# A LayerNorm moved behind the block loop, and a softmax reciprocal computed on GpSimd and ScalarE instead of VectorE

## The chip, the cores and the metric

One Trainium2 chip (trn2), eight NeuronCores. Each core works on one of eight sequences of 2048 tokens by 1024 features, with no exchange between cores. The metric is the device time in microseconds (us) of the slowest core.

## What is computed

Each sequence goes through a recurrent attention layer (RWKV) and then through two layers of local attention with a gated feed-forward net, each in a sandwich of LayerNorms and residuals. Cut to what matters:

```python
x = x + _layernorm(_L0_attn_ref(_layernorm(x), ...))      # RWKV: k, v, r products, scan over time, output product
x = x + _layernorm(_L0_ffn_ref(_layernorm(x), ...))       # two layers of the following
# _L0_ffn_ref, one layer:
q, k, v = split(shift_token(x) @ wqkv)                    # 8 heads of 64
q, k = rotary_xpos(l2norm(q) * qs, l2norm(k) * ksc)
sim = where(mask, -max, einsum(q, k))                     # windows of 512, looking one window back
attn = softmax(sim)
x = x + (attn @ v) @ wo
h = layernorm(shift_token(x)) @ w1 + b1
x = x + (a * gelu(g)) @ w2 + b2
```

The LayerNorm that the change moves is the inner `_layernorm(x)` of the second line, between the RWKV part and the two layers. The reciprocal that it moves is the division in `softmax(sim)`.

## The kernel before

The program is a list of instructions for each engine, in the order in which the Python code adds them, with explicit semaphore waits. `p.add("v", ...)` appends to VectorE (DVE), "s" to ScalarE (ACT), "g" to GpSimd (POOL), "pe" to TensorE, and `p.dma("y", ...)` to the queue of SyncE. Every engine works through its list in order. On DVE, ACT and POOL each instruction also waits for the one before it on the same engine to end. `p.tok(engine)` is a token that is reached when all that was added so far for this engine has ended.

**Front.** The sequence is loaded and transposed into XF, 128 partitions (features) by 8 chunks by 2048 tokens. The RWKV part then goes over 8 blocks of 256 tokens in a software pipeline of ten turns (L888). A turn has, in this order: LN1, mixing and the k and v products of block it (`emit_ln1_mixk_kwave`, L544); the scan over two halves of block it-1 (`emit_slot`, L411); the moves of k and v out of PSUM and the r product of block it; the output product, its LayerNorm (LN2) and the residual addition of block it-2 (`emit_wo_ln2`, L702). Behind LN2, still for block it-2, stands LN3 (`emit_ln3`, L809), whose result goes to the DRAM tensor ysp. A LayerNorm here is: squares on ACT (L815), two sums over features as products with a column of ones on TensorE (L820, L829), three operations on a row of 256 on DVE (L836 to L843), Ln and Exp on ACT for the inverse root (L849, L853), two products that spread the rows over 128 partitions (L857, L861), and eight subtractions and eight multiplications on DVE (L867, L872). LN1 has the same parts at L555 to L616, LN2 at L738 to L797. After the loop XF is stored to the DRAM tensor xsp (L904), and the first attention layer starts when this store, the last ysp store and all engines are done (`t_front`, L905, used as `gate`, L956). That gate releases the weight loads on POOL's queue (L958).

**Attention.** Each of the two layers goes over four blocks of 512 tokens. In each, after the q, k and v products, 32 steps (8 heads by 4 groups of 128 queries) run in a loop (L1299), 256 in all. A turn it of the loop adds: the scores of step it on TensorE (`emit_scores`); for step it-1 the negated row maxima on DVE (L1207, L1211, L1215), the exponentials with row sums on ACT (L1219 and L1223, into PRB and two columns of RRF), and then the normalisation (`emit_vnorm`): addition of the two sums (L1236), reciprocal (L1239), scaling of the 128x640 probabilities (L1242), all on DVE; for step it-2 five transposes on TensorE (L1251) and their copy by ACT (L1264); for step it-3 the product with v (L1279) and its copy by DVE (L1291). Scores of step it wait for the exponentials of step it-2.

**Feed-forward.** A LayerNorm, 22 pairs of products with Gelu and the closing product, again over blocks of 512 tokens.

Of the kernel before, what the change touches and what calls it, by code (L numbers as in the profile page):

```python
# [10 lines left out]
AF = mybir.ActivationFunctionType  # L11
# [196 lines left out]
def build(nc, stage):  # L208
# [34 lines left out]
    with es:  # L243
# [25 lines left out]
        def smw(nm):  # L269
            o, w = SMALL_OFF[nm]  # L270
            return SMW[:, o:o + w]
# [47 lines left out]
        with rwkv_scope as rs:  # L319
# [54 lines left out]
            def fill(dst, val):  # L374
                def f(e, dst=dst, val=val):
# [10 lines left out]
                  "t_gb": None, "t_vnum2": None, "t_y0": None,  # L386
                  "t_ln3pe": None, "t_ln3v": None,
# [156 lines left out]
            def emit_ln1_mixk_kwave(b):  # L544
# [7 lines left out]
                if ST["t_ln3pe"] is not None:  # L552
                    ws.append(ST["t_ln3pe"])
# [103 lines left out]
                wv_mx = [ST["t_y0"]] if ST["t_y0"] is not None else []  # L657
                ST["t_vw"] = mixwave(WV, "tmv", XKv, 4, None, mx_wait=wv_mx)
# [43 lines left out]
            def emit_wo_ln2(bb):  # L702
# [103 lines left out]
                if stage >= 2:  # L806
                    emit_ln3(bb, xfb)

            def emit_ln3(bb, xfb):  # L809
                col = bb * TB  # L810
                m3row = RRF[0:1, 1024:1024 + TB]
                r3row = RRF[0:1, 1280:1280 + TB]
                s3row = RRF[0:1, 1536 + 12:1536 + 12 + TB]
                def sqr3(e, xfb=xfb):
                    return e.activation(XKk[:], xfb, AF.Square)  # L815
                p.add("s", sqr3, inc=True, waits=[ST["t_ln2v"]])
                t_x2 = p.tok("s")
                for c in range(CH):
                    def m0(e, c=c, xfb=xfb):
                        return e.matmul(PBS[0][0:1, 0:TB], cbf("ones1"),  # L820
                                        xfb[:, c, :], start=(c == 0),
                                        stop=(c == CH - 1))
                    w = []
                    if c == 0:
                        w = [ST["t_ln2v"], ST["t_revs"]]
                    p.add("pe", m0, waits=w)
                for c in range(CH):
                    def m1(e, c=c):
                        return e.matmul(PBS[1][0:1, 0:TB], cbf("ones1"),  # L829
                                        XKk[:, c, :], start=(c == 0),  # L830
                                        stop=(c == CH - 1))
                    p.add("pe", m1, inc=(c == CH - 1),
                          waits=([t_x2] if c == 0 else ()))
                t_st3 = p.tok("pe")
                def r1(e):
                    return e.tensor_scalar(m3row, PBS[0][0:1, 0:TB],  # L836
                                           1.0 / D, None, ALU.mult)
                p.add("v", r1, waits=[t_st3])
                def r2(e):
                    return e.tensor_tensor(s3row, m3row, m3row, ALU.mult)  # L840
                p.add("v", r2)
                def r3(e):
                    return e.scalar_tensor_tensor(s3row, PBS[1][0:1, 0:TB],  # L843
                                                  1.0 / D, s3row, ALU.mult,
                                                  ALU.subtract)
                p.add("v", r3, inc=True)
                t_var = p.tok("v")
                def r4(e):
                    return e.activation(s3row, s3row, AF.Ln,  # L849
                                        bias=smw("eps")[0:1, :])  # L850
                p.add("s", r4, waits=[t_var])
                def r6(e):
                    return e.activation(r3row, s3row, AF.Exp, scale=-0.5)  # L853
                p.add("s", r6, inc=True)
                t_rows3 = p.tok("s")
                def b1(e):
                    return e.matmul(PBS[0][:, 0:TB], c32("ones", 0, 1),  # L857
                                    m3row, start=True, stop=True)
                p.add("pe", b1, waits=[t_rows3])
                def b2(e):  # L860
                    return e.matmul(PBS[1][:, 0:TB], c32("ones", 0, 1),  # L861
                                    r3row, start=True, stop=True)
                p.add("pe", b2, inc=True)
                t_bc3 = p.tok("pe")
                for c in range(CH):
                    def a1(e, c=c, xfb=xfb):
                        return e.tensor_tensor(XC[:, c, :], xfb[:, c, :],  # L867
                                               PBS[0][:, 0:TB], ALU.subtract)
                    p.add("v", a1, waits=([t_bc3] if c == 0 else ()))
                for c in range(CH):  # L870
                    def a2(e, c=c):
                        return e.tensor_tensor(XKv[:, c, :], XC[:, c, :],  # L872
                                               PBS[1][:, 0:TB], ALU.mult)
                    w = []
                    if c == 0:
                        w = [ST["t_vw"]]
                        if ST["t_y0"] is not None:
                            w.append(ST["t_y0"])
                    p.add("v", a2, waits=w)
                t_ap3 = p.tok("v")  # L880
                ST["t_y0"] = p.dma("y", "ysp0",
                                   ysp_h[:, :, col:col + TB], XKv[:],
                                   waits=[t_ap3])
                ST["t_ln3pe"] = t_bc3
                ST["t_ln3v"] = t_ap3
# [18 lines left out]
            t_xsp = p.dma("y", "xsp", xsp_h, XF[:], waits=[t_rwkv_done])  # L904
            t_front = [t_xsp, p.tok("v"), p.tok("s"), p.tok("pe")]  # L905
            t_y0 = ST["t_y0"]
# [18 lines left out]
        def emit_layer(l, t_prev_writes, t_front, t_gate_prev):  # L925
# [60 lines left out]
            for fb in range(NF):  # L986
# [901 lines left out]
```

How the kernel before makes its waits and increments, by code:

```python
            def body(e):  # L191
                for fn, inc, waits in self.items[eng_name]:
                    for sem, val in waits:
                        e.wait_ge(sem, val)
                    instr = fn(e)
                    if inc is True:
                        instr.then_inc(self.sem[eng_name], 1)
                    elif isinstance(inc, tuple) and inc[0] == "dma":
                        instr.then_inc(self.dsem[inc[1]], 16)
```

## Time and profile before

| | us |
|---|---|
| timed runs, median of 2 | 5548.21 (5535.59 to 5560.83) |
| the profiled execution's own time | 5352.63 |
| its span on the slowest core (core 5) | 5351.1 |
| spans of the eight cores | 5319.6 to 5351.1 |
| TensorE busy | 2853.4 (53%) |
| VectorE busy | 2131.0 (40%) |
| ScalarE busy | 1064.0 (20%) |
| GpSimd busy | 38.3 (1%), 46 instructions |

The profile's page gives the busy time of each engine, then the span in 40 slices with the granted TensorE clock, the DMA queues, the chain of work that ended last, and the costliest groups of instructions. A group's row has the line, the engine, the operation, what it writes and reads, the shapes and the count, then busy time and mean duration, then how long the engine had been idle just before these instructions and what ended most of that idle time. The profiled execution is shorter than the median of the timed runs by 196 us; what is read from the trace belongs to the profiled execution.

### The profile page before, as it was taken

How to read it: one execution, taken by the hardware profiler on the slowest of the kernel's cores; microseconds unless marked ns; L12 is line 12 of the kernel's file. 1: busy time of each engine (PE TensorE's matmuls, PEld its weight loads, DVE VectorE, ACT ScalarE, POOL GpSimd, SP SyncE). 2: the span in 40 equal slices, each digit the busy share in tenths (PEclk: the TensorE clock that was granted, in tenths of full speed). 3: DMA queues.
4: the chain of work that ended last, by engine and by line, in shares of the span. 5: the costliest groups of instructions: out<-in, count | busy, mean ns of one | idle time of the engine just before them, and what ended most of it. 6: DMA issues, size and time to landing. Idle time of an engine off the chain costs nothing.

```text
span 5351.1 us, 43509 instructions; the slowest of 8 cores (5319.6 to 5351.1 us)
## 1 busy us (share of the span) xinstructions
PE 2853.4 (53%) x12752; PEld 1343.4 (25%) x12752; DVE 2131.0 (40%) x4565; ACT 1064.0 (20%) x2053; POOL 38.3 (1%) x46
## 2 busy tenths in 40 slices
PE   2323233322256555566666873655655666668732
PEld 2222122211122222222222331222222222223311
DVE  3566665566142434333322231424343333222334
ACT  0322222222031222223111110322222231111100
POOL 0000000000000000000000000000000000000000
PEclk9666666565555656565878987555565658789865
DMA  6000000000401000000900003000000008000012
GB/s 100 0 1 4 4 4 5 4 4 4 103 1 32 1 32 1 31 1 1 153 16 16 16 1 76 1 32 1 32 1 32 0 6 148 16 16 14 3 55 79
DMA packets 92664, 140.22 MB, mean 26 GB/s; under 512 B 2064, under 2 KB 57616, under 8 KB 92304
## 3 DMA queue, kind: packets, MB, share of 16 engines
q0 software_dynamic: 30176, 61.32, 7.2%
q1 hardware_dynamic: 62256, 76.12, 4.5%
q8 instruction: 107, 1.75, 0.1%
q14 instruction: 125, 1.02, 0.1%
HBM read 156.81 MB, written 33.55 MB: 36 GB/s over the span
## 4 chain that ended last, share of the span: by engine, by line
PE 36%; DVE 35%; ACT 9%; issue 9%; DMA 4%; another core or an unknown queue 3%; DVEq 2%; ACTq 0%; SPq 0%; POOL 0%; POOLq 0%
PE pb_l L1578 6%; PE pa_l L1048 5%; PE pa_l L1317 4%; ACT PRB_l L1219 4%; DVE RRF L1207 3%; PE pba_l L1528 3%; PE pbg_l L1542 3%; PE pb_l L1542 3%; PE pb_l L1528 3%; DMA YB<-ysp 2%; DVE PRB_l L1242 2%; DVEq L194 2%; PE pb L640 2%; DVE RRF L1211 1%
## 5 line engine op out<-in xcount | busy, mean ns | idle before, releaser
L1163 PE MATMUL pa_l<-KR_l,QH_l 64*128 64x512 bf16 x256 | 149.0, 582 | 428.7 <-ACT PRB_l L1223 401.6
L1578 PE MATMUL pb_l<-HACT_l,W2P_l 128*128 128x512 bf16 x1408 | 319.8, 390 | 42.5 <-DVE YB L1594 29.1
L1219 ACT ACTIVATE PRB_l<-pa_l,RRF 128x512 bf16<-128x512 f32 x256 | 176.2, 688 | 749.3 <-DVE RRF L1215 749.3
L640 PE MATMUL pb<-XKk,WR 128*128 128x256 bf16 x512 | 72.2, 314 | 380.4 <-ACT KF L675 380.4
L1528 PE MATMUL pba_l<-HB_l,W1I_l 128*128 128x512 bf16 x704 | 179.2, 401 | 153.5 <-DVE HB_l L1505 153.5
L1317 PE MATMUL pa_l<-OH_l,WOF_l 64*128 64x512 bf16 x512 | 220.9, 627 | 32.3 <-DVE YB L1331 27.1
L1064 ACT ACTIVATE SQB_l<-pa_l 128x512 bf16<-128x512 f32 x64 | 38.2, 598 | 891.6 <-PE pa_l L1048 887.2
L1251 PE MATMUL pbf_l<-CBF,PRB_l 128*128 128x128 bf16 x1280 | 188.2, 313 | 47.5 <-DVE PRB_l L1242 47.5
L1236 DVE TENSOR_TENSOR RRF<-RRF 128x1 f32<-128x1 f32 x256 | 40.8, 159 | 426.8 <-ACT PRB_l L1223 426.8
L1023 PE MATMUL pa_l<-WQKV_l,HQ_l 128*128 128x512 bf16 x256 | 73.9, 460 | 256.3 <-DMA MSK_l<-cstbf 146.5
L1578 PEld LDWEIGHTS pb_l<-HACT_l,W2P_l 128*128 128x128 bf16 x1408 | 139.9, 100 | 222.4 <-issue 67.9
L1207 DVE TENSOR_REDUCE RRF<-pa_l 128x1 f32<-128x512 f32 x256 | 177.2, 692 | 41.5 <-PE pa_l L1188 15.8
L1279 PE MATMUL bsa_l<-PTB_l,VR_l 128*64 128x128 bf16 x1280 | 189.1, 311 | 4.8 <-DVE OH_l L1291 4.8
L1264 ACT ACTIVATE PTB_l<-pbf_l 128x640 bf16<-128x640 bf16 x256 | 180.3, 704 | 34.7 <-PE pbf_l L1251 11.6
L1594 DVE SCALAR_TENSOR_TENSOR YB<-pb_l,SMW,YB 128x512 bf16<-128x512 f32 x64 | 48.0, 750 | 330.6 <-PE pb_l L1578 325.2
L1048 PE MATMUL pa_l<-HQ_l,WQSW_l 128*128 128x512 bf16 x512 | 153.3, 473 | 35.9 <-DVE QA_l L1070 35.9
L1048 PE MATMUL pa_l<-HQ_l,WQKV_l 128*128 128x512 bf16 x512 | 137.6, 436 | 56.9 <-DVE VR_l L1035 28.6
L1542 PE MATMUL pbg_l<-HB_l,W1I_l 128*128 128x512 bf16 x704 | 167.3, 380 | 0.0
L1542 PE MATMUL pb_l<-HB_l,W1I_l 128*128 128x512 bf16 x704 | 166.3, 379 | 0.0
L1528 PE MATMUL pb_l<-HB_l,W1I_l 128*128 128x512 bf16 x704 | 166.3, 379 | 0.0
L640 PEld LDWEIGHTS pb<-XKk,WR 128*128 128x128 bf16 x512 | 56.8, 112 | 395.7 <-issue 382.4
L1177 PE MATMUL pa_l<-MSK_l,CBF 128*128 128x512 bf16 x256 | 156.0, 609 | 0.0
(223 smaller groups left out, 4492.1 us busy)
## 6 DMA issues: line engine op xcount, KB each, us to landing
W1I_l<-w1i POOLq DMA_DIRECT2D x10, 2048.0 KB, 44.8
YB<-ysp SPq DMA_DIRECT2D x16, 1024.0 KB, 8.9
ysp<-YB SPq DMA_DIRECT2D x16, 1024.0 KB, 5.8
W2P_l<-w2p POOLq DMA_DIRECT2D x10, 1024.0 KB, 89.6
RT_l<-rot SPq DMA_DIRECT2D x8, 1024.0 KB, 10.2
out<-OT SPq DMA_DIRECT2D x16, 512.0 KB, 2.6
WQKV_l<-wqkv POOLq DMA_DIRECT2D x2, 3072.0 KB, 31.5
XTOK<-x POOLq DMA_DIRECT2D x1, 4096.0 KB, 31.5
```

The costliest lines, as they stand in the source:

```text
L640: return e.matmul(pslot(bank0, oc), W[:, kc, oc * 128:oc * 128 + 128], dst[:, kc, :], start=(kc == 0), stop=(kc == CH - 1))
L1048: return e.matmul(PA[oc][:], W_[:, kc, cols[0] + oc * 128: cols[0] + oc * 128 + 128], HQ[:, kc, :], start=(kc == 0), stop=(kc == CH - 1))
L1177: return e.matmul(sA[:, 0:512], cbf("ident"), mA, start=False, stop=True)
L1207: return e.reduce_max(nmA, sA[:, 0:512], axis=AX.X, negate=True)
L1219: return e.activation(PRB[:, par, 0:512], sA[:, 0:512], AF.Exp, bias=nm, accum_out=s1c)
L1251: return e.transpose(PBF2[par][:, kk * 128:kk * 128 + 128], PRB[:, par, kk * 128:kk * 128 + 128], cbf("ident"))
L1264: return e.activation(PTB[:, par, :], PBF2[par][:], AF.Copy)
L1279: return e.matmul(BSA[0:64, 0:128], VR[:, qc + kk, h * 64:h * 64 + 64], PTB[:, par, kk * 128:kk * 128 + 128], start=(kk == 0), stop=(kk == 4))
L1317: return e.matmul(PA[oc4][:], WOF[0:64, kc, oc * 128:oc * 128 + 128], OH[0:64, kc, :], start=(kc == 0), stop=(kc == CH - 1))
L1528: return e.matmul(bA[:], W1I[:, kc, (2 * j) * 128:(2 * j) * 128 + 128], HB[:, kc, :], start=(kc == 0), stop=(kc == CH - 1))
L1542: return e.matmul(bG[:], W1I[:, kc, (2 * j + 1) * 128: (2 * j + 1) * 128 + 128], HB[:, kc, :], start=(kc == 0), stop=(kc == CH - 1))
L1578: return e.matmul(PB_[oc4][:], W2P[:, j, oc * 128:oc * 128 + 128], HACT[:, j, :], start=(j == 0), stop=(j == NJ - 1))
```

## The change

The change does two things.

It takes LN3 out of `emit_wo_ln2` and deletes `emit_ln3`. A new loop over the 8 blocks stands after the RWKV loop, behind the store of XF to xsp. It has the same operations in the same shapes. The sums and the spread rows are in the PSUM banks 6 and 7 instead of 0 and 1, and the rows in the scratch of the other LayerNorms. In this loop the squares of a block wait for the sums of the block before, and the first sum of a block waits for the last multiplication of the block before. The waits of LN1 and of the v mixing on LN3 go away.

In `emit_vnorm` the addition of the two row sums goes to POOL, the reciprocal is replaced by Ln and then Exp with scale -1 on ACT, and the scaling on DVE waits for ACT.

```diff
@@ emit_ln1_mixk_kwave
                 ws = [s0_ev[2 * b + 1], ST["t_ln2v"]]
-                if ST["t_ln3pe"] is not None:
-                    ws.append(ST["t_ln3pe"])
...
-                wv_mx = [ST["t_y0"]] if ST["t_y0"] is not None else []
-                ST["t_vw"] = mixwave(WV, "tmv", XKv, 4, None, mx_wait=wv_mx)
+                ST["t_vw"] = mixwave(WV, "tmv", XKv, 4, None)
@@ emit_wo_ln2
                 ST["t_ln2v"] = p.tok("v")
-                if stage >= 2:
-                    emit_ln3(bb, xfb)
@@ after the loop
             t_xsp = p.dma("y", "xsp", xsp_h, XF[:], waits=[t_rwkv_done])
+            t_y0 = None
+            v_apply = ST["t_ln2v"]
+            t_st3 = None
+            t_ap3 = None
+            if stage >= 2:
+                for b in range(NB):
+                    col = b * TB
+                    xfb = XF[:, :, col:col + TB]
+                    ws3 = [v_apply] if b == 0 else [t_st3]
+                    def sqr3(e, xfb=xfb):
+                        return e.activation(XKk[:], xfb, AF.Square)
+                    p.add("s", sqr3, inc=True, waits=ws3)
+                    t_x2 = p.tok("s")
+                    for c in range(CH):
+                        def m0(e, c=c, xfb=xfb):
+                            return e.matmul(PBS[6][0:1, 0:TB], cbf("ones1"),
+                                            xfb[:, c, :], start=(c == 0),
+                                            stop=(c == CH - 1))
+                        w = []
+                        if b == 0 and c == 0:
+                            w = [v_apply, ST["t_aevs"]]
+                        elif c == 0:
+                            w = [t_ap3]
+                        p.add("pe", m0, waits=w)
...
+                        w = []
+                        if c == 0 and t_y0 is not None:
+                            w.append(t_y0)
+                        p.add("v", a2, waits=w)
+                    t_ap3 = p.tok("v")
+                    t_y0 = p.dma("y", "ysp0",
+                                 ysp_h[:, :, col:col + TB], XKv[:],
+                                 waits=[t_ap3])
             t_front = [t_xsp, p.tok("v"), p.tok("s"), p.tok("pe")]
-            t_y0 = ST["t_y0"]
@@ emit_vnorm
                     def vn1(e, s1c=s1c, s2c=s2c):
                         return e.tensor_tensor(s1c, s1c, s2c, ALU.add)
-                    p.add("v", vn1, waits=[st_ex[it]])
-                    def vn2(e, s1c=s1c):
-                        return e.reciprocal(s1c, s1c)
-                    p.add("v", vn2)
+                    p.add("g", vn1, inc=True, waits=[st_ex[it]])
+                    t_g1 = p.tok("g")
+                    def vr1(e, s1c=s1c):
+                        return e.activation(s1c, s1c, AF.Ln)
+                    p.add("s", vr1, waits=[t_g1])
+                    def vr2(e, s1c=s1c):
+                        return e.activation(s1c, s1c, AF.Exp, scale=-1.0)
+                    p.add("s", vr2, inc=True)
+                    t_rc = p.tok("s")
                     def vn3(e, s1c=s1c, par=par):
                         return e.tensor_scalar(PRB[:, par, :], PRB[:, par, :],
                                                s1c, None, ALU.mult)
-                    p.add("v", vn3)
+                    p.add("v", vn3, waits=[t_rc])
                     st_pn[it] = p.tok("v")
```

## Rows read from the trace of the kernel before

**Rows 1.** Spans of the cores: the longest, us and mean granted TensorE clock.

```profile
core 5: 5351.1 us, clock 0.665
```

**Rows 2.** Busy time by stretch: from:to, length, PE, PEld, DVE, ACT, POOL, PEclk.

```profile
300.00:1340.00 1040.00, 305.62 (x1940) 219.90 (x1941) 642.89 (x1261) 248.98 (x356) 0.00 (x0) 0.61 0.01 4
...
1520.00:1663.00 143.00, 86.13 (x442) 42.96 (x441) 67.19 (x222) 62.22 (x160) 0.00 (x0) 0.50 0.00 1
```

**Rows 3.** The page's costliest groups, attention steps.

```profile
L1219 ACT ACTIVATE PRB_l<-pa_l,RRF 128x512 bf16<-128x512 f32 x256 | 176.2, 688 | 749.3 <-DVE RRF L1215 749.3
...
L1236 DVE TENSOR_TENSOR RRF<-RRF 128x1 f32<-128x1 f32 x256 | 40.8, 159 | 426.8 <-ACT PRB_l L1223 426.8
```

**Rows 4.** Timeline of one attention step: start, duration, engine, line, operation, [idle before].

```profile
1560.98 0.20 ACT L1223 ACTIVATION_READ_ACCUMULATOR PRB_l<-pa_l,RRF 128x1 f32 x1
1561.27 0.70 ACT L1264 ACTIVATE PTB_l<-pbf_l 128x640 bf16<-128x640 bf16 x1
...
1561.34 0.16 DVE L1236 TENSOR_TENSOR RRF<-RRF 128x1 f32<-128x1 f32 x1 [1.66 <-ACT PRB_l L1223]
...
1561.88 0.39 DVE L1242 TENSOR_SCALAR PRB_l<-PRB_l,RRF 128x640 bf16<-128x640 bf16 x1
...
1563.94 0.16 DVE L1215 TENSOR_TENSOR RRF<-RRF 128x1 f32<-128x1 f32 x1
1564.26 0.69 ACT L1219 ACTIVATE PRB_l<-pa_l,RRF 128x512 bf16<-128x512 f32 x1 [2.29 <-DVE RRF L1215]
...
1565.76 0.16 DVE L1236 TENSOR_TENSOR RRF<-RRF 128x1 f32<-128x1 f32 x1 [1.65 <-ACT PRB_l L1223]
```

**Rows 5.** Groups of POOL instructions: busy us, mean ns.

```profile
L178 POOL DMA_DIRECT2D W1I_l<-w1i x12 | 10.5, 909 | 2333.1 <-DMA VR_l<-VR_l 2333.1
...
L973 POOL MEMSET KR_l<- 128x2048 bf16 x2 | 3.7, 1828 | 0.0
...
L1873 POOL MEMSET const-float32-0.0<- 128x1 f32 x1 | 0.1, 98 | 0.5 <-issue 0.5
```

**Rows 6.** Timeline of ACT: the instruction with the fewest columns.

```profile
2563.51 0.22 ACT L1429 ACTIVATE SQ_l<-YLC 128x4 bf16<-128x4 bf16 x1
```

**Rows 7.** Timeline of DVE in the front: around LN3 of blocks 4, 5 and 7.

```profile
861.47 3.06 DVE L802 TENSOR_TENSOR XF<-XF,XKk 128x256 bf16<-128x256 bf16 x8
868.78 0.41 DVE L836 TENSOR_SCALAR RRF<-pb 1x256 f32<-1x256 f32 x1 [4.25 <-PE pb L829]
...
887.71 4.10 DVE L611 TENSOR_TENSOR XC<-XF,pb 128x256 f32<-128x256 bf16 x8 [3.81 <-PE pb L605]
...
1194.92 0.17 DVE L419 SCALAR_TENSOR_TENSOR M<-SMW,M 128x8 f32<-128x8 f32 x1
...
1336.00 3.06 DVE L802 TENSOR_TENSOR XF<-XF,XKk 128x256 bf16<-128x256 bf16 x8
...
1352.48 4.10 DVE L872 TENSOR_TENSOR XKv<-XC,pb 128x256 bf16<-128x256 f32 x8
...
1373.45 0.17 DVE L980 TENSOR_SCALAR YLC<-SMW 128x8 bf16<-128x8 f32 x1 [16.88 <-DMA xsp<-XF]
```

**Rows 8.** Timeline of TensorE at the sums of LN3 and LN1.

```profile
864.79 1.86 PE L820 MATMUL pb<-XF,CBF 128*1 128x256 bf16 x8 [11.90 <-DVE XF L802]
866.74 1.86 PE L829 MATMUL pb<-XKk,CBF 128*1 128x256 bf16 x8
...
873.51 1.87 PE L560 MATMUL pb<-XF,CBF 128*1 128x256 bf16 x8
```

**Rows 9.** DMA issues from 1300 to 1440: KB, us from issue to landing.

```profile
ysp<-XKv SPq DMA_DIRECT2D x1, 512.0 KB, 4.5
```

**Rows 10.** Table loads on ACT, the group at Tanh: busy us, mean ns.

```profile
L688 ACT ACT_TABLE_LOAD x8 | 10.3, 1283 | 74.8 <-PE pb L640 74.8
```

**Rows 11.** Timeline of ACT: Ln and Exp of LN1.

```profile
884.33 0.51 ACT L593 ACTIVATE RRF<-RRF,SMW 1x256 f32<-1x256 f32 x1 [8.68 <-DVE RRF L587]
884.93 0.42 ACT L597 ACTIVATE RRF<-RRF 1x256 f32<-1x256 f32 x1
```

More of the change, by code:

```diff
@@ L385, in build @@
             ST = {"pend": None, "sg": 0, "t_exps": None, "t_vnum": None,
-                  "t_gb": None, "t_vnum2": None, "t_y0": None,
-                  "t_ln3pe": None, "t_ln3v": None,
+                  "t_gb": None, "t_vnum2": None,
                   "t_vwk": None, "t_vwk_s1": None, "t_wkvr_done": None,
@@ L805, in emit_wo_ln2 @@
                 ST["t_ln2v"] = p.tok("v")
-                if stage >= 2:
-                    emit_ln3(bb, xfb)
[L809 to L885, printed above, removed]
@@ L904, in build, with m1, r1, r2 @@
             t_xsp = p.dma("y", "xsp", xsp_h, XF[:], waits=[t_rwkv_done])
+            t_y0 = None
[22 more added lines that the diff above has]
+                        p.add("pe", m0, waits=w)
+                    for c in range(CH):
+                        def m1(e, c=c):
+                            return e.matmul(PBS[7][0:1, 0:TB], cbf("ones1"),
+                                            XKk[:, c, :], start=(c == 0),
+                                            stop=(c == CH - 1))
+                        p.add("pe", m1, inc=(c == CH - 1),
+                              waits=([t_x2] if c == 0 else ()))
+                    t_st3 = p.tok("pe")
+                    def r1(e):
+                        return e.tensor_scalar(murow, PBS[6][0:1, 0:TB],
+                                               1.0 / D, None, ALU.mult)
+                    p.add("v", r1, waits=[t_st3])
+                    def r2(e):
+                        return e.tensor_tensor(scrap, murow, murow, ALU.mult)
+                    p.add("v", r2)
+                    def r3(e):
+                        return e.scalar_tensor_tensor(sdrow, PBS[7][0:1, 0:TB],
+                                                      1.0 / D, scrap, ALU.mult,
+                                                      ALU.subtract)
+                    p.add("v", r3, inc=True)
+                    t_var = p.tok("v")
+                    def r4(e):
+                        return e.activation(sdrow, sdrow, AF.Ln,
+                                            bias=smw("eps")[0:1, :])
+                    p.add("s", r4, waits=[t_var])
+                    def r6(e):
+                        return e.activation(rstdrow, sdrow, AF.Exp, scale=-0.5)
+                    p.add("s", r6, inc=True)
+                    t_rows3 = p.tok("s")
+                    def b1(e):
+                        return e.matmul(PBS[6][:, 0:TB], c32("ones", 0, 1),
+                                        murow, start=True, stop=True)
+                    p.add("pe", b1, waits=[t_rows3])
+                    def b2(e):
+                        return e.matmul(PBS[7][:, 0:TB], c32("ones", 0, 1),
+                                        rstdrow, start=True, stop=True)
+                    p.add("pe", b2, inc=True)
+                    t_bc3 = p.tok("pe")
+                    for c in range(CH):
+                        def a1(e, c=c, xfb=xfb):
+                            return e.tensor_tensor(XC[:, c, :], xfb[:, c, :],
+                                                   PBS[6][:, 0:TB],
+                                                   ALU.subtract)
+                        p.add("v", a1, waits=([t_bc3] if c == 0 else ()))
+                    for c in range(CH):
+                        def a2(e, c=c):
+                            return e.tensor_tensor(XKv[:, c, :], XC[:, c, :],
+                                                   PBS[7][:, 0:TB], ALU.mult)
+                        w = []
[6 more added lines that the diff above has]
+                                 waits=[t_ap3])
```

## The prediction, made before the changed kernel ran

> **What bounds the kernel now.** I read the cores first: core 5 has the longest span, 5351.1 us, at a mean granted clock of 0.665 [rows 1], inside a profiled execution of 5352.6 us, and the other cores lie within 32 us of it. Every sum below is made on that execution. The two timed runs lie near 5548.2 us, 196 us above it; I add my differences to the median too and name both results.
>
> Then the stretches [rows 2]. In the front loop (300 to 1340) VectorE (DVE) is busy 643 of 1040 us and TensorE 306. In an attention stretch (1520 to 1663) no engine is above 86 of 143 us, TensorE has its lower clock (granted 0.50, 1.2 GHz), and GpSimd (POOL) does nothing. So neither stage is bound by one full engine. The groups of instructions tell why for attention [rows 3]: the 256 rows of the exponential at L1219 had waited 749.3 us for DVE, and the 256 of the DVE add at L1236 had waited 426.8 us for ScalarE (ACT). They wait for each other in turn.
>
> The timeline of one step of that loop shows the ring [rows 4]. ACT finishes L1223 at 1561.18. DVE starts the add L1236 at 1561.34, then the reciprocal L1239, and the scaling L1242 at 1561.88; the copy L1291 and the next step's maxima follow, the last of them, L1215, ending at 1564.10. ACT takes up the next exponential at 1564.26 and ends L1223 0.16 us before the next L1236, at 1565.76. The period is 4.42 us. DVE works in program order and everything between L1236 and L1215 stands in one row, so whatever delays L1242 delays the ring by the same amount. The other ACT work (the copy L1264, 0.70 us) and all of TensorE fit inside: L1264 would need to end only by the next L1219, 2.3 us after its own end.
>
> **Part 1, the softmax normalisation (256 steps).** Before, from the end of L1223 to the start of the scaling: 1561.18 to 1561.88, 0.70 us. After, the same interval is a chain over three engines:
> - handoff ACT to POOL: no row shows it. ACT to DVE and DVE to ACT both take 0.16 us [rows 4]; I take that.
> - the add on POOL, 128x1: no row. Nearest rows: POOL's memset of 128x1 takes 0.098 us, that of 128x2048 takes 1.83 [rows 5], and the same add on DVE takes 0.159 [rows 3]. The two memsets differ by 1.73 us over 2047 columns, so one column costs next to nothing, and the question is the fixed cost of an instruction that reads two operands. I take the add on DVE plus the memset's fixed cost, 0.26 us. Ends: 0.10 below (a POOL instruction with nothing to read), and above 0.91, the dearest of POOL's repeated DMA issues [rows 5], the only rows in which its software does more than fill; 1.83 is the outermost.
> - handoff POOL to ACT: 0.16.
> - Ln and Exp on 128x1: the ACT row with the fewest columns is the Square of 128x4 at 0.22 us [rows 6]. Two of these with the 0.09 between ACT neighbours (1561.18 to 1561.27, [rows 4]): 0.53.
> - handoff ACT to DVE: 0.16.
>
> Sum 0.16 + 0.26 + 0.16 + 0.53 + 0.16 = 1.27 us, against 0.70: 0.57 us more each step, 256 x 0.57 = **+146 us**. The add and the reciprocal leave DVE (0.54 us start to start), but DVE only waits in that time. With the ends of the POOL add: 0.41 to 1.22 us a step, +105 to +312 us; with 1.83, +548. Queued behind the new waits: on DVE L1242, L1291 and the next maxima (in the ring, counted); on ACT the copy L1264, which would start 0.09 and end 0.79 us after the second small activation, while the next L1219 starts 0.16 + 2.38 us after it (1561.88 to 1564.26): 1.75 us to spare. TensorE's second product waits for L1264 but its result is taken by L1291 one step later, so nothing is late there. Behind POOL's adds stand only the next stage's weight loads, which wait for the end of attention anyhow.
>
> The Trainium skill (GPSIMD Engine Reference, section Elementwise — side-by-side cycle accounting) speaks against this move: an add there goes through two software dispatch hops against DVE's one, and DVE stays the rule for elementwise work. Its figures for 2048 columns (4497 ns in all, 2.6 cycles per element at 1.2 GHz) leave about 60 ns of fixed cost; by that estimate the step grows by 0.37 us and the part costs 95 us. No row here has a two-input POOL instruction.
>
> **Part 2, the third LayerNorm (LN3).** In the loop it stands between the end of the residual add L802 and the next DVE work [rows 7]. For a block with another LayerNorm behind it: L802 ends at 864.53, L836 starts at 868.78, three row operations and the applies follow, then LN1's row operations, and LN1's apply L611 starts at 887.71. That is 23.18 us. But LN1's sums were cheap only because LN3's applies covered them: TensorE ran L560 from 873.51 on [rows 8], under LN3's applies. Without LN3 LN1 has to show its own sums: 4.25 (as L836's wait) + 1.45 (three row operations of 0.41 with the gaps as between neighbours) + 3.81 (L611's wait) = 9.51 us. Saved: 13.67 us, for blocks 0 to 4: 68.4. Blocks 5 and 6 are followed by DVE work that needs nothing new (L419 at 1194.92 starts without a wait), so the whole of LN3 is saved, 17.6 us each by the last block (below): 35.2. Taken out of the loop: 103.6 us.
>
> After the loop, the last L802 ends at 1339.06. Before, one LN3 followed (DVE done at 1356.58), then the store of xsp, whose end DVE awaits 16.88 us until 1373.45 [rows 7]. Now eight LN3 blocks follow one another: the first sum of a block waits for the applies of the block before, so they do not overlap, and only the Square runs ahead. That gains nothing: in the old loop already L829, which needs the Square, follows L820 without a wait [rows 8]. Each block costs 1339.06 to 1356.58 plus 0.1, 17.6 us; eight cost 140.9. The xsp store now lies beside them, and only the last ysp store, 4.5 us [rows 9], is left at the end. So the gate of the next stage opens at 1339.06 + 140.9 + 4.6 = 1484.6 instead of 1373.45: +111.1, against 103.6 saved. Net **+7 us**. If a block's sums could be hidden too it would be 7 x 4.25 = 30 less (-23); the waits written in the change exclude it. The removed waits on t_y0 and t_ln3pe held nothing that DVE waited for.
>
> **Sum.** 146 + 7 = +153 us. On the profiled execution: 5352.6 + 153 = 5506. On the median of the runs: 5548.2 + 153 = 5701 us, which I give. About 2% (111 us here) is what a measurement of this kernel can tell from no change.
>
> **Rivals.**
> - POOL is dear: its add with the dispatch costs 0.9 us or more. For: it runs by software, a DMA issue takes it 0.91 us [rows 5]. Against: a bare memset takes 0.098. At 0.91: 312 + 7, 5867 us; at 1.83, 6103.
> - Cheap handoffs: the add at 0.10 and the three handoffs at 0.10 instead of 0.16 (neighbours on one engine are 0.09 apart, [rows 4]): 0.93 - 0.70 = 0.23 us a step, 59 + 7 = +66, 5614 us, no change that can be told. Against: both directions between ACT and DVE show 0.16.
> - Table loads: if Ln and Exp of the same step need different tables, two loads of 1.283 us stand in each step, 256 x 2.57 = 657 us more: 6358. Against: Ln L593 and Exp L597 follow one another 0.09 us apart with no load between them [rows 11]; the loads stand where Tanh (L688, [rows 10]) or Gelu comes in and where Ln follows one of these. The Trainium skill (ScalarE: Activation LUTs, section Table sets: the hidden batching unit) would price a load at about 2.7 us; the trace has 1.283, and I use that.
> - Faster: the chain on POOL and ACT is hidden and only DVE's relief counts. The place is DVE's queue between L1215 and L1242: it would need work that does not wait, and would decide if more than 0.57 us of ready DVE work stood ahead of L1242. Then -256 x 0.54 + 7 = -131, 5417 us. Against: DVE sat idle 1.66 us before L1236 in every step, and its order is fixed; L1291 stands behind L1242, not ahead.
> - LN3 was covered in the loop and its removal returns nothing: +146 + 111 = +257, 5805 us. Against: DVE's row from L836 to L549 has no other work in its gaps.
>
> **How the numbers follow.** Forecast 0.70; POOL dear 0.10; table loads 0.03; LN3 not returned 0.05; cheap handoffs 0.08; faster 0.04. Slower by over 2%: 0.70 + 0.10 + 0.03 + 0.05 = 0.88, of which I move 0.03 to "same", since the lowest end of the forecast (0.10 for the add, +112) touches the bound: 0.85. Same 0.11, faster 0.04. The range runs from the cheap handoffs, 5614, rounded to 5610, to the dear POOL add at 0.91, 5867, rounded to 5870; it leaves out the faster case, the table loads and the far end of POOL, under 2 in 10 together.
>
> **What the profile would show.** Step period of attention 4.99 us instead of 4.42, with DVE's wait before L1242's successor about 2.8 us (1.66 + 1.27 - 0.16, the add and reciprocal gone) and released by ACT's second small activation; POOL with 256 adds of 0.1 to 0.4 us; no new table loads. The front loop's iterations 13.7 us shorter, then eight blocks of 17.6 us with nothing overlapping them, and the gate about 7 us later than before. I would be wrong if the POOL row or the gaps around it are several tenths of a microsecond longer, if a table load stands in the steps, or if the loop's iterations shrink by less than 13 us.

## The result, and the profile after

| | before | after |
|---|---|---|
| profiled execution, us | 5352.6 | 5489.9 |
| span of the slowest core, us | 5351.1 | 5488.4 |
| median of all timed runs, us | 5498.4 (10 runs) | 5581.5 (13 runs) |
| ratio of the undisturbed runs | 1 | 1.0266 (95% interval 1.0183 to 1.0348) |

The change makes the kernel about 2.7% slower; no change (1) lies outside the interval, but the interval begins below 2%, so the runs do not settle whether the loss is over 2%. In some executions one half of the chip runs at a lower clock and takes longer; the ratio leaves those out, and the medians of all runs do not, which is why these differ less. The profiled executions differ by 137 us.

The page of the kernel after, first the busy times, then the groups of the attention step (line, engine, operation, out<-in, count, busy us, mean ns, idle before and its releaser):

```profile
PE 2894.5 (53%) x12752; PEld 1348.0 (25%) x12752; DVE 2048.6 (37%) x4053; ACT 1170.3 (21%) x2565; POOL 87.9 (2%) x302
...
L1242 DVE TENSOR_SCALAR PRB_l<-PRB_l,RRF 128x640 bf16<-128x640 bf16 x256 | 98.9, 386 | 695.2 <-ACT RRF L1238 695.2
...
L1214 ACT ACTIVATE PRB_l<-pa_l,RRF 128x512 bf16<-128x512 f32 x256 | 176.5, 689 | 612.7 <-DVE RRF L1210 612.7
```

VectorE has 82 us less to do and the kernel is 137 us longer. The wait for the exponentials, 426.8 us before the add in [rows 3], is now a wait of 695.2 us before the scaling, for ScalarE's second small activation (L1238). That is 268 us more waiting, against some 139 us (256 x 0.54, work with its gaps) that left VectorE: 129 us.

One step on the timeline (start, duration, engine, line), which answers to [rows 4]:

```profile
1580.09 0.19 ACT L1218 ACTIVATION_READ_ACCUMULATOR PRB_l<-pa_l,RRF 128x1 f32 x1
...
1580.49 0.19 POOL L1231 TENSOR_TENSOR RRF<-RRF 128x1 f32<-128x1 f32 x1 [4.74 <-ACT PRB_l L1218]
1580.83 0.20 ACT L1235 ACTIVATE RRF<-RRF 128x1 f32<-128x1 f32 x1 [0.54 <-POOL RRF L1231]
...
1581.12 0.20 ACT L1238 ACTIVATE RRF<-RRF 128x1 f32<-128x1 f32 x1
1581.42 0.71 ACT L1264 ACTIVATE PTB_l<-pbf_l 128x640 bf16<-128x640 bf16 x1
...
1581.50 0.39 DVE L1242 TENSOR_SCALAR PRB_l<-PRB_l,RRF 128x640 bf16<-128x640 bf16 x1 [2.70 <-ACT RRF L1238]
...
1583.88 0.69 ACT L1214 ACTIVATE PRB_l<-pa_l,RRF 128x512 bf16<-128x512 f32 x1 [1.75 <-DVE RRF L1210]
...
1585.41 0.19 POOL L1231 TENSOR_TENSOR RRF<-RRF 128x1 f32<-128x1 f32 x1 [4.74 <-ACT PRB_l L1218]
```

From 1580.49 to 1585.41 the period is 4.92 us; it was 4.42. Part by part, from the end of the exponentials (1580.28) to the scaling (1581.50): handoff 0.21, add 0.19, handoff 0.15, Ln, gap and Exp 0.49, handoff 0.18. That makes 1.22 us where it was 0.70.

The front, on the timeline of VectorE and TensorE, first the last block of the loop, then the second block of the new pass and the gate, which answer to [rows 7, 8]:

```profile
1234.29 2.27 DVE L798 TENSOR_TENSOR XF<-XF,XKk 128x256 bf16<-128x256 bf16 x6 [0.46 <-DVE XF L798]
1240.81 0.41 DVE L854 TENSOR_SCALAR RRF<-pb 1x256 f32<-1x256 f32 x1 [4.25 <-PE pb L847]
...
1254.22 1.87 PE L836 MATMUL pb<-XF,CBF 128*1 128x256 bf16 x8 [8.62 <-DVE XKv L891]
1255.88 1.91 PE L847 MATMUL pb<-XKk,CBF 128*1 128x256 bf16 x8
1257.97 0.41 DVE L854 TENSOR_SCALAR RRF<-pb 1x256 f32<-1x256 f32 x1 [3.90 <-PE pb L847]
...
1377.71 0.17 DVE L975 TENSOR_SCALAR YLC<-SMW 128x8 bf16<-128x8 f32 x1 [4.07 <-DMA ysp<-XKv]
```

The loop ends at 1236.56 instead of 1339.06, 102.5 us earlier. The eight blocks follow one another at 17.16 us (1240.81 to 1257.97), and the gate opens at 1377.71 instead of 1373.45: 4.3 us later. The first product of the attention layer starts at 1432.1 instead of 1430.7, since the weight loads behind the gate took 54.4 us here and 57.2 there. These are two different cores, 1 and 5; the medians of the gate over the eight cores are 1372.2 before and 1377.7 after, 5.5 us later.

Where the 137 us are, by the start times of three lines in the two traces (the scaling L1242, the output product L1317, the first product L1023 or L1018):

| stretch, us | before, core 5 | after, core 1 | longer by | longer by, mean of the eight cores |
|---|---|---|---|---|
| up to the first attention product | 1430.7 | 1432.1 | 1.4 | 6.7 |
| steps: first scaling of a block to its output product, eight blocks | 1128.3 | 1254.8 | 126.5 | 125.6 |
| between two blocks of a layer: output product to the next first scaling, six times | 839.4 | 850.6 | 11.2 | 10.9 |
| everything else | 1952.7 | 1950.8 | -1.9 | 1.3 |

So the steps hold nearly all of it (157.2 us in the first block against 141.1). Some 11 us more stand in the stretches between the blocks, which the prediction did not count.

### The profile page after: what moved, and what is told of

It is laid out like the page before. It is cut to its first block, busy times and chain, and to the rows that moved or that the text cites. A ratio compares the mean times of both kernels' runs of the same rounds, so it can differ in the third digit from the quotient of the medians.

```text
span 5488.4 us, 44508 instructions; the slowest of 8 cores (5462.3 to 5488.4 us)
## 1 busy us (share of the span) xinstructions
PE 2894.5 (53%) x12752; PEld 1348.0 (25%) x12752; DVE 2048.6 (37%) x4053; ACT 1170.3 (21%) x2565; POOL 87.9 (2%) x302
## 3 DMA queue, kind: packets, MB, share of 16 engines
q8 instruction: 107, 1.75, 0.1%
## 4 chain that ended last, share of the span: by engine, by line
PE 42%; DVE 31%; ACT 10%; issue 7%; DMA 4%; another core or an unknown queue 3%; DVEq 1%; ACTq 0%; SPq 0%; POOL 0%; POOLq 0%
PE pb_l L1578 6%; PE pa_l L1043 5%; PE pa_l L1317 4%; ACT PRB_l L1214 4%; DVE RRF L1202 3%; PE pba_l L1528 3%; PE pbg_l L1542 3%; PE pb_l L1542 3%; PE pb_l L1528 3%; PE pa_l L1158 2%; DMA YB<-ysp 2%; PE pa_l L1172 2%; ACT PRB_l L1218 2%; PE pb L637 2%
## 5 line engine op out<-in xcount | busy, mean ns | idle before, releaser
L1242 DVE TENSOR_SCALAR PRB_l<-PRB_l,RRF 128x640 bf16<-128x640 bf16 x256 | 98.9, 386 | 695.2 <-ACT RRF L1238 695.2
L1317 PE MATMUL pa_l<-OH_l,WOF_l 64*128 64x512 bf16 x512 | 220.9, 627 | 32.3 <-DVE YB L1331 27.1
L1251 PE MATMUL pbf_l<-CBF,PRB_l 128*128 128x128 bf16 x1280 | 177.1, 303 | 95.9 <-ACT PTB_l L1264 72.7
L1018 PE MATMUL pa_l<-WQKV_l,HQ_l 128*128 128x512 bf16 x256 | 74.3, 462 | 246.4 <-DMA MSK_l<-cstbf 131.3
L1264 ACT ACTIVATE PTB_l<-pbf_l 128x640 bf16<-128x640 bf16 x256 | 180.6, 705 | 31.5 <-PE pbf_l L1251 7.3
L1158 PEld LDWEIGHTS pa_l<-KR_l,QH_l 64*128 64x128 bf16 x256 | 26.1, 102 | 531.9 <-issue 530.9
```

The source lines that it names most:

```text
L1158: return e.matmul(sA[:, 0:512], QH[pq:pq + 64, tcp, w0:w0 + 128], KR[pq:pq + 64, tcp, w0:w0 + 512], start=True, stop=False)
L1264: return e.activation(PTB[:, par, :], PBF2[par][:], AF.Copy)
L1317: return e.matmul(PA[oc4][:], WOF[0:64, kc, oc * 128:oc * 128 + 128], OH[0:64, kc, :], start=(kc == 0), stop=(kc == CH - 1))
```

## The experiments

The ratios compare with the kernel before, run on the same chip beside each experiment. Spans are of single profiled executions, and they are also set against the two above, which were run apart; the cores of one execution differ by up to 32 us, so small differences are read from the steps. A period is read from one step of the first attention block, a gate is the start of the first VectorE instruction of the attention layer. "The steps" are the eight stretches of the table above, on the mean of the eight cores: 1127.5 us before, 1253.1 in the changed kernel.

### The softmax part alone

```diff
 kernel before, with emit_vnorm of the changed kernel; LN3 in the loop
```

> LN3 stays in the block loop as before; only the softmax normalisation is the changed one (add on GpSimd, Ln and Exp on ScalarE). Theory (the ring grows by the handoffs): step period of attention 4.92 us instead of 4.42, 256 x 0.50 = +128 us, span about 5480, ratio to before 1.024; the gate of the first attention layer opens at 1373.5 us as before. Rival (the moved LayerNorm carries part of the loss): clearly under 1.02, with the rest in the run that moves LN3 alone.

The period is 4.92 us and the gate opens at 1373.6. The span of the slowest core is 5492.0 us, 141 us above before and 4 above the changed kernel. The group of the scaling has the same wait as in the changed kernel:

```profile
L1247 DVE TENSOR_SCALAR PRB_l<-PRB_l,RRF x256: 385/386/388, 1520.4 to 4513.6; 128x640 bf16<-128x640 bf16 x128
...
  ACT RRF L1243: 697.8, 256
```

(The view by line: durations minimum, median and maximum in ns, first and last start; below it, how long the engine was idle until what released it, in us and times.) The steps take 1257.9 us, 130 more than before, and the stretches between the blocks 12.9 more. So the softmax part carries the whole loss, most of the 11 us between the blocks included. The timed runs gave no ratio; this rests on the profiled executions.

### LN3 alone

```diff
 changed kernel, with emit_vnorm as before (add, reciprocal, scaling on "v")
```

> LN3 stands behind the loop; the softmax normalisation is that of before. Theory (what leaves the loop comes back behind it): gate at 1377.7 us instead of 1373.5, step period 4.42, span within 8 us of before, ratio 1.000 to 1.002. Rival (LN3 was covered in the loop): +111 us less 0, ratio 1.02. Rival (the store of xsp beside the pass gives a gain): ratio under 0.998.

The ratio is 1.0008 (0.9961 to 1.0056). The period is 4.41 us.

```profile
1340.82 1.86 PE L836 MATMUL pb<-XF,CBF 128*1 128x256 bf16 x8 [8.62 <-DVE XKv L891]
1342.48 1.91 PE L847 MATMUL pb<-XKk,CBF 128*1 128x256 bf16 x8
...
1378.91 0.17 DVE L975 TENSOR_SCALAR YLC<-SMW 128x8 bf16<-128x8 f32 x1 [3.92 <-DMA ysp<-XKv]
```

The gate is at 1378.9, 1.2 later than expected and 5.5 after before's. The steps take 1127.9 us, as before, and the stretches between the blocks 4.2 more. What leaves the loop comes back behind it, and the rival that LN3 had been covered in the loop (+111 us, 1.02) is out. The rival of a gain (under 0.998) is not excluded by the ratio, whose interval reaches below it; the later gate speaks against it.

### The add back on VectorE, Ln and Exp left on ScalarE

```diff
-                    p.add("g", vn1, inc=True, waits=[st_ex[it]])
-                    t_g1 = p.tok("g")
+                    p.add("v", vn1, waits=[st_ex[it]])
+                    t_g1 = p.tok("v")
```

> As the changed kernel, but the add of the two sums goes back to VectorE; Ln and Exp stay on ScalarE. Theory (each station and each handoff costs its own time, GpSimd is not special): from the end of L1218 to the scaling 0.16 + 0.16 + 0.16 + 0.20 + 0.09 + 0.20 + 0.18 = 1.15 us instead of 1.22, period 4.85, 18 us less than the changed kernel. Rival (GpSimd is the cause): most of the 0.50 us goes away, period 4.5.

```profile
1590.44 0.16 DVE L1231 TENSOR_TENSOR RRF<-RRF 128x1 f32<-128x1 f32 x1 [1.65 <-ACT PRB_l L1218]
1590.75 0.20 ACT L1235 ACTIVATE RRF<-RRF 128x1 f32<-128x1 f32 x1 [0.48 <-DVE RRF L1231]
1591.04 0.20 ACT L1238 ACTIVATE RRF<-RRF 128x1 f32<-128x1 f32 x1
...
1591.42 0.39 DVE L1242 TENSOR_SCALAR PRB_l<-PRB_l,RRF 128x640 bf16<-128x640 bf16 x1 [0.82 <-ACT RRF L1238]
...
1595.30 0.16 DVE L1231 TENSOR_TENSOR RRF<-RRF 128x1 f32<-128x1 f32 x1 [1.65 <-ACT PRB_l L1218]
```

The period is 4.86 us and the slowest core's span 5467.6, 21 us under the changed kernel (18 expected). The steps take 1234.2 us, 18.9 less. With Ln and Exp on ScalarE, GpSimd in place of VectorE accounts for only 0.06 us of the 0.50. The trip to ScalarE and back is the rest: from the add's end to the scaling it is 0.82 us (1590.60 to 1591.42) against 0.38 before (1561.50 to 1561.88). Of these 0.44 us, 0.33 are the two activations with their gap (0.49) in place of one reciprocal (0.16), and 0.11 are two handoffs (0.15, 0.18) in place of two gaps between neighbours (0.11 each).

### The reciprocal back on VectorE, the add left on GpSimd

```diff
-                    p.add("s", vr1, waits=[t_g1])
-                    p.add("s", vr2, inc=True)
-                    t_rc = p.tok("s")
+                    p.add("v", vn2, waits=[t_g1])     # e.reciprocal(s1c, s1c)
+                    t_rc = p.tok("v")
```

> As the changed kernel, but with the reciprocal on VectorE; only the add is on GpSimd. Theory: 0.21 + 0.19 + 0.15 + 0.16 + 0.11 = 0.82 us instead of 0.70 in before, period 4.54, 30 us above the kernel that moves LN3 alone, 100 us below the changed kernel. Rival (GpSimd is the cause): period above 4.8.

```profile
1593.18 0.19 POOL L1231 TENSOR_TENSOR RRF<-RRF 128x1 f32<-128x1 f32 x1 [4.42 <-ACT PRB_l L1218]
1593.55 0.16 DVE L1235 RECIPROCAL RRF<-RRF 128x1 f32<-128x1 f32 x1 [2.05 <-POOL RRF L1231]
1593.88 0.39 DVE L1239 TENSOR_SCALAR PRB_l<-PRB_l,RRF 128x640 bf16<-128x640 bf16 x1 [0.18 <-DVE RRF L1235]
```

The period is 4.61 us (maxima at 1590.15 and 1594.76), 0.07 more than expected, and the span 5405.1, 45 us above the run that moves LN3 alone (30 expected) and 83 below the changed kernel (100 expected). The steps take 1176.3 us, 48 more than with LN3 alone. So the add on GpSimd costs 0.19 us a step (4.61 against 4.42) where the reciprocal stays on VectorE, and only 0.06 where the next instruction is on another engine anyway. The direction holds, the sum was 0.07 short: the scaling starts 0.17 us after the reciprocal's end (1593.71 to 1593.88) where neighbours in [rows 4] were 0.11 apart. Here the scaling is written with a wait on the reciprocal beside the one that every VectorE instruction has on its neighbour; in the code of before it had that one alone. That this costs the 0.06 is argued, not shown. The reciprocal's start, 0.18 after GpSimd's end, is 0.03 above the 0.15 I had taken.

### A second add on GpSimd

```diff
+                    p.add("g", vn0, inc=True, waits=[st_ex[it]])   # s1c + s2c into a spare column
-                    p.add("g", vn1, inc=True, waits=[st_ex[it]])
+                    p.add("g", vn1, inc=True)
```

> The changed kernel with one more 128x1 add on GpSimd ahead of the one there, into a spare column. Theory (the chain is in the ring to its full length): 0.19 + 0.10 = 0.29 us more a step, period 5.21, 74 us more than the changed kernel. Rival (there is slack between the engines): less than 0.1 us a step.

```profile
1591.82 0.19 POOL L1234 TENSOR_TENSOR RRF<-RRF 128x1 f32<-128x1 f32 x1 [4.73 <-ACT PRB_l L1218]
1592.15 0.19 POOL L1231 TENSOR_TENSOR RRF<-RRF 128x1 f32<-128x1 f32 x1
```

The adds start 0.33 us apart and the period grows by exactly that, from 4.92 to 5.25 (exponentials at 1590.29 and 1595.54), 84 us over 256 steps. There is no slack between the engines. I had expected 0.29 with the 0.10 gap of other neighbours; two neighbours on GpSimd are 0.14 apart. The spans of cores 4 to 7 are 80 us above the same cores of the changed kernel on the mean; cores 0 to 3 had a lower clock (0.650 to 0.655) and are not compared.

### The kernel before, with the normalisation one turn later

```diff
                     if 1 <= it <= n_its:
                         emit_vmex(it - 1, sc_tok[it - 1])
-                        emit_vnorm(it - 1)
-                    if 2 <= it <= n_its + 1:
-                        emit_tp(it - 2)
...
+                    if 2 <= it <= n_its + 1:
+                        emit_vnorm(it - 2)
+                    if 3 <= it <= n_its + 2:
+                        emit_tp(it - 3)
```

with three buffers for PRB and its columns, and the product with v another turn later.

> The kernel before, with the normalisation one turn later: in turn it VectorE takes the maxima of step it-1 first and then adds, inverts and scales step it-2, whose exponentials ended a turn ago (three buffers for the probabilities, transposes and the product with v one turn later). Theory (the normalisation counts because it stands in the ring between VectorE and ScalarE): VectorE needs no wait before it any more; the period falls from 4.42 us to the work of the fullest engine, VectorE 2.86 us with its gaps or TensorE about 3.1 us at its lower clock: 3.0 to 3.3 us, 290 to 360 us less, ratio 0.935 to 0.95. Rival (the steps are bound by something else, such as the scores waiting for the exponentials two steps back): period above 4.2, ratio over 0.99.

The trace is read on core 2. Cores 0 to 3 span 5006.8 to 5030.6 us, about 6% under before; there is no ratio, and the shortest of the four timed executions took 5032.1 us. In a stretch of 80 us there are 25 scalings, 3.2 us each, where before had 18. Core 2's groups:

```profile
L1220 ACT ACTIVATE PRB_l<-pa_l,RRF 128x512 bf16<-128x512 f32 x256 | 175.9, 687 | 431.8 <-DVE RRF L1216 423.6 <-DVE RRF L1237 8.1
...
L1243 DVE TENSOR_SCALAR PRB_l<-PRB_l,RRF 128x640 bf16<-128x640 bf16 x256 | 98.8, 386 | 28.1 <-DVE RRF L1240 0.9
L1293 DVE CAST OH_l<-bsa_l 64x128 bf16<-64x128 f32 x256 | 72.3, 283 | 113.9 <-PE bsa_l L1281 104.7 <-DVE PRB_l L1243 1.1
...
L1237 DVE TENSOR_TENSOR RRF<-RRF 128x1 f32<-128x1 f32 x256 | 40.7, 159 | 30.9 <-DVE RRF L1216 3.0 <-ACT PRB_l L1224 2.7
```

VectorE no longer waits for the exponentials: before the add L1237 it was idle 30.9 us in 256 steps, 2.7 of them for ScalarE, where it was 426.8 before; the 28.1 before the scaling are the plain gaps. The same arithmetic, off the ring, makes the step 1.2 us shorter. The rival that something else bounds the steps is out.

### The changed kernel, with the same deferral

```diff
 changed kernel, with the reordering of the run above (emit_vnorm(it - 2) behind emit_vmex(it - 1))
```

> The changed kernel with the same deferral: add on GpSimd, Ln and Exp on ScalarE, but a turn later. Theory: the chain over three engines is hidden completely, VectorE has 0.54 us less a step, ScalarE 0.6 us more (2.8 us); TensorE's 3.1 us is the longest. Period 3.0 to 3.3 us, within 0.1 us of the deferral of the kernel before; the 0.50 us a step that the change cost is gone. Rival (the cost is ScalarE's or GpSimd's work itself, not its place): still 0.4 to 0.5 us a step above the other deferral, 100 to 130 us.

My theory missed here. The ratio is 0.9984 (0.9923 to 1.0045), and cores 0 to 3 span 5325.6 to 5357.6 us: 121 to 157 us under the same cores of the changed kernel, but over 300 above those of the other deferral, far more than even the rival had. Core 2's step, as a timeline:

```profile
1591.09 0.37 ACT L1219 ACTIVATE PRB_l<-pa_l,RRF 128x128 bf16<-128x128 f32 x1
1591.35 0.19 ACT L1219 ACTIVATION_READ_ACCUMULATOR PRB_l<-pa_l,RRF 128x1 f32 x1
1591.64 0.20 ACT L1236 ACTIVATE RRF<-RRF 128x1 f32<-128x1 f32 x1
...
1591.93 0.20 ACT L1239 ACTIVATE RRF<-RRF 128x1 f32<-128x1 f32 x1
...
1592.31 0.39 DVE L1243 TENSOR_SCALAR PRB_l<-PRB_l,RRF 128x640 bf16<-128x640 bf16 x1 [2.24 <-ACT RRF L1239]
```

GpSimd's add of step it-2 was done long ago, so Ln (L1236) follows the exponentials without a wait. But it follows them: in ScalarE's queue Ln and Exp of step it-2 stand behind the exponentials of step it-1. These wait for the maxima, and the scaling waits for Exp. The ring VectorE, ScalarE, VectorE is closed again through the order of ScalarE's queue, with no data that needs it. Only GpSimd's station fell out: the period is 4.47 us, 0.45 less than the changed kernel's, which is, within 0.01, 0.21 + 0.19 + 0.15 less the 0.09 between ScalarE's neighbours.

### The same, with ScalarE's part queued ahead

```diff
+                    if 2 <= it <= n_its + 1:
+                        emit_vnorm(it - 2)        # GpSimd's add, Ln, Exp
                     if 1 <= it <= n_its:
                         emit_vmex(it - 1, sc_tok[it - 1])
                     if 2 <= it <= n_its + 1:
-                        emit_vnorm(it - 2)
+                        emit_vscale(it - 2)       # the scaling on VectorE
```

> As the deferral of the changed kernel, but GpSimd's add and ScalarE's Ln and Exp of step it-2 are queued ahead of the exponentials of step it-1, and only the scaling on VectorE stays behind the maxima of step it-1. Theory (in the first deferral Ln and Exp stood behind the new exponentials in ScalarE's queue, so the scaling still waited a full trip to ScalarE): the period falls from 4.47 to 3.1 to 3.4 us, as in the deferral of the kernel before (about 3.2), about 300 us less, ratio to before 0.93 to 0.95. Rival (GpSimd's add beside a busy VectorE, or the added ScalarE work itself, costs the time): period stays above 4.2.

The ratio is 0.9431 (0.9326 to 0.9535), the slowest core's span 5042.1 us, and 25 scalings fall in 80 us again. The groups, against those of the run above (first the failed deferral on core 2, then this one):

```profile
L1215 ACT ACTIVATE PRB_l<-pa_l,RRF 128x512 bf16<-128x512 f32 x256 | 175.9, 687 | 601.7 <-DVE RRF L1211 601.7
L1243 DVE TENSOR_SCALAR PRB_l<-PRB_l,RRF 128x640 bf16<-128x640 bf16 x256 | 98.8, 386 | 565.4 <-ACT RRF L1239 565.4
```

```profile
L1216 ACT ACTIVATE PRB_l<-pa_l,RRF 128x512 bf16<-128x512 f32 x256 | 175.9, 687 | 277.7 <-DVE RRF L1212 268.8
L1251 DVE TENSOR_SCALAR PRB_l<-PRB_l,RRF 128x640 bf16<-128x640 bf16 x256 | 98.8, 386 | 74.1 <-ACT RRF L1240 55.8 <-DVE RRF L1212 2.9
```

Three instructions more per step on GpSimd and ScalarE, the same ones as in the changed kernel, and the step is as short as with the reciprocal on VectorE. The order of one queue is worth 1.3 us a step, and the changed kernel's cost was the place of the chain in the ring, not the work that it gives GpSimd and ScalarE.

### LN3's sums under the applies of the block before

```diff
+                    if b + 1 < NB:
+                        t_sum = ln3_sums(b + 1)   # into banks 4, 5 or 6, 7 in turn
                     for c in range(CH):
                         def a1(e, c=c, xfb=xfb, q=q):
```

> The changed kernel with the LN3 pass overlapped: two pairs of PSUM banks in turn, so that TensorE sums block b+1 while VectorE applies block b. Theory (each block of the pass shows its two sums, 4.25 us): 7 blocks x 4.2 us, the gate of attention opens 29 us earlier, at about 1349 us, and a block of the pass takes 13.4 us instead of 17.6. Rival (the Square or the handoffs set the pace): under 1 us a block.

A block takes 13.37 us (applies at 1246.83 and 1260.20), as expected:

```profile
1246.83 4.10 DVE L896 TENSOR_TENSOR XC<-XF,pb 128x256 f32<-128x256 bf16 x8 [3.52 <-PE pb L888]
1248.24 1.92 PE L847 MATMUL pb<-XKk,CBF 128*1 128x256 bf16 x8
1251.03 4.10 DVE L902 TENSOR_TENSOR XKv<-XC,pb 128x256 bf16<-128x256 f32 x8
...
1255.23 0.41 DVE L862 TENSOR_SCALAR RRF<-pb 1x256 f32<-1x256 f32 x1
```

The row operation L862 now follows the applies without a wait. The gate opens at 1353.3 instead of 1377.7, 24 us earlier (29 expected, from 4.2 us a block; 3.8 came off the 17.16, and the pass starts 1.4 us later on this core), and the slowest core's span is 5464.0, also 24 less.

### The store of xsp issued ahead of the last LN3

```diff
+                if bb == NB - 1:
+                    ST["t_xsp"] = p.dma("y", "xsp", xsp_h, XF[:], waits=[ST["t_ln2v"]])
                 if stage >= 2:
                     emit_ln3(bb, xfb)
```

> The kernel before with one move: the store of xsp is issued ahead of the last block's LN3 and its ysp store. Theory (of the 16.9 us that VectorE awaits the store, only the last ysp store's 4.5 are left, and the changed kernel hides the same part): gate at 1361 us instead of 1373.5, span 12 us less. Rival (the two stores collide and the last ysp store ends as late as xsp did): under 3 us.

```profile
1342.90 0.33 SPq L178 DMA_DIRECT2D xsp<-XF  x1
1360.41 0.51 SPq L178 DMA_DIRECT2D ysp<-XKv  x1
1364.52 0.17 DVE L983 TENSOR_SCALAR YLC<-SMW 128x8 bf16<-128x8 f32 x1 [4.18 <-DMA ysp<-XKv]
```

From the end of the last residual add to the gate it is 21.7 us (it ends just before the issue at 1342.90), against 34.4 (1339.06 to 1373.45) before. Core 5 of before is the extreme of its eight, though: over the cores it is 21.4 to 22.4 us here and 33.0 to 34.4 before, medians 21.5 and 33.3, so 11.8 less (12 expected). The loop ended later in this execution, by 2.8 us in the median, so the gate itself is only some 9 us earlier; spans are not compared here. What the changed kernel gains at this place one moved line gives without moving LN3.

### A faster kernel

```diff
 LN3 behind the loop with overlapped sums; add, reciprocal and scaling on VectorE, one turn later
```

> Candidate for a faster kernel: LN3 behind the loop with the sums overlapped, and the normalisation on VectorE as before but a turn later. Theory (the two stages add up): gate at 1350 us instead of 1373.5, 23 us less than the deferral alone, span near 5000 us, ratio to before 0.93 to 0.94.

The ratio to before is 0.9317 (0.9246 to 0.9389), the slowest core's span 5008.4 us. The gate is at 1353.1, 20 us before that of the kernel before, and a step takes 3.2 us. It is 6.8% faster than before, and both of its parts were expected.

## Why the prediction was right, and where not

The ratio was forecast at 1.0276 (5701 over 5548.2) and measured at 1.0266. On the profiled executions it was +153 us against +137. The mechanism was right; that the sum came so close is in part luck. The steps were priced 20 us too high (146 against 126.5), and 11 us between the blocks of a layer, which no term of the sum held, made good half of it. The absolute figure is another matter: 5701 us, with a range from 5610, against a median of 5581.5, which lies below that range. Before was 5548.2 in the first two timed runs and 5498.4 in all ten. I had seen that the median lay 196 us above the profiled execution and still put the whole difference on top of it, with a range from the costs alone. The sum on the profiled execution, 5506, was nearer to the profiled execution after (5489.9) than the figure I gave was to the median. The step that failed is the choice of the base.

Point by point:
- *The attention steps form a ring, and what delays the scaling delays the step.* Right, and shown from both sides: 0.33 us added on GpSimd came out as 0.33 us of period, and the deferral that takes the normalisation out of the ring made the step 1.2 us shorter.
- *The chain's terms* (us): handoff to GpSimd 0.16 forecast, 0.21 measured; add 0.26, 0.19; handoff to ScalarE 0.16, 0.15; Ln and Exp with their gap 0.53, 0.49; handoff to VectorE 0.16, 0.18. Together 1.27 and 1.22. The step grew by 0.50 instead of 0.57; 256 steps cost 126.5 us instead of 146. The add, the one operation without a row, was nearest to VectorE's 0.159, and my allowance of the memset's 0.098 on top was too much by 0.07; the handoffs took back part of it.
- *Work taken off VectorE is worth nothing here.* Right: 82 us less work, 268 us more waiting.
- *The copy L1264 has 1.75 us to spare.* It ended at 1582.13 and the next exponentials began at 1583.88: 1.75.
- *No table loads.* Right: the groups of table loads keep their counts, and Ln and Exp of a step are 0.09 apart (1581.03 to 1581.12).
- *LN3 hides LN1's sums in the loop, so 13.67 us leave for five blocks and 17.6 for two.* The loop ended 102.5 us earlier, 103.6 forecast. By the ends of the last residual add of each block (medians of the eight cores) the first five blocks became shorter by 13.7, 12.1, 14.0, 13.9 and 14.2 us, 68.0 together (68.4 forecast), and the next two by 17.7 and 16.8. One of the five lies under the 13 us that the prediction named as a sign of being wrong; the others make up for it.
- *A block of the pass costs 17.6 us, the Square ahead gains nothing.* 17.16. The second sum's products started 1.66 us after the first's (1254.22 to 1255.88) instead of 1.95 [rows 8], and the wait for both fell from 4.25 to 3.90. In the loop L829 had no wait in its row, and I took that as proof that the Square did not hold it. It did, by 0.3 us: the Square ended at 866.59, 0.15 before L829 started.

```profile
864.68 1.91 ACT L815 ACTIVATE XKk<-XF 128x2048 bf16<-128x2048 bf16 x1 [13.97 <-DVE XF L802]
```

Seven times 0.35 is 2.4 us of the 4.4 by which the pass with its store came out shorter than forecast (141.15 against 145.5); the loop gave back 1.1 less, hence +4.3 and not +7.5 at the gate (5.5 in the medians).

- *The store of xsp is hidden and only the last ysp store is left.* Right: 4.07 us of wait at the gate, and the experiment with the early store gave 11.8 us for it alone.
- *LN3's move is neutral.* Right: +4.3 us at the gate, ratio 1.0008 by itself.

Of the rivals, dear GpSimd is out (its add took 0.19 us, and its place cost 0.06 to 0.19 of the 0.50 us a step, by what stands behind it), the table loads are out, and the faster case is out for the reason given: nothing ready stood ahead of the scaling. The rule of the Trainium skill (GPSIMD Engine Reference, section Elementwise — side-by-side cycle accounting), that elementwise work belongs on VectorE, agrees with the outcome. The estimate of 60 ns of fixed cost, worked out from that section's figures, was too low: the add took 191 ns on average. But the trace gives another weight to it: most of the loss is the trip to ScalarE, and most of that is two activations in place of one reciprocal.

What stays open: why the stretches between the blocks of a layer grew by 11 us, though they did so by 12.9 with the softmax part alone and by 4.2 with LN3 alone; and why a handoff takes 0.15 us in one case and 0.21 in another.

## What to carry to other kernels

Before moving work off a busy engine, look whether that engine is waiting at that place: if two engines wait for each other once a step, the price of an operation is its whole chain with every handoff (here 0.15 to 0.21 us each), times the number of steps. The larger gain is to give the waiting engine another step's work, one turn deferred, and then every queue on the way must be ordered so, since one small instruction queued behind the next step's large one closes the ring again. A stage that is taken out of a pipelined loop gives back only what it did not cover for its neighbours, and behind the loop it costs its full length unless its blocks are overlapped.

## What the runs showed of the hardware

- An add of 128x1 on GpSimd took 0.19 us, as against 0.16 on VectorE; two dependent ones start 0.33 us apart. ScalarE's Ln and Exp on 128x1 took 0.20 each.
- GpSimd's adds beside a busy VectorE, in the last deferral of the changed form, still took 0.19 us (192 ns on average), and so did one that started at 1606.86 beside VectorE's maximum over PSUM (1606.63 to 1607.32): between these two no contention is to be seen.
- With the ring opened a step was still 3.2 us at the granted clock of 0.50, while VectorE's work with its gaps is 2.86 (4.42 less the wait of 1.66, and the gap of 0.10 that stays): there VectorE waited for TensorE's product with v, 104.7 us in 256 steps of the deferral of the kernel before.
